# Constant matmuls in the drain of a routing stage, a new order of two VectorE operations, and a ring of 24 gathered rows

**Profile.** How to read it: one execution, slowest core, us unless ns; L and a number is a source line. 1 busy time by engine, 2 the same in 40 slices (tenths; PEclk the granted TensorE clock), 3 DMA queues, 4 the chain that set the end, 5 groups by cost and what they waited for, 6 DMA issues and landing times.

```text
span 310.6 us, 5886 instructions
## 1 busy us (share of the span) xinstructions
PE 251.6 (81%) x1753; PEld 194.2 (63%) x1753; DVE 174.8 (56%) x534; ACT 139.9 (45%) x446; POOL 203.7 (66%) x263
## 2 busy tenths in 40 slices
PE   8678999999984499989999999998697998991000
PEld 4345665666543386768888988887586876780000
DVE  1769999999966046664444444442343424420093
ACT  3479898989854346653323333323232333330000
POOL 7365766667441777558868877888788888876300
PEclk9999999999975569999999999999999999998555
DMA  7997676975441358767677777777756555554799
GB/s 236 381 354 258 216 248 205 348 239 164 142 151 46 107 158 243 220 177 161 136 176 140 156 160 155 177 160 174 161 110 151 100 86 96 94 74 53 143 384 332
DMA packets 32542, 56.45 MB, mean 182 GB/s; under 512 B 3840, under 2 KB 19200, under 8 KB 32512
## 3 DMA queue, kind: packets, MB, share of 16 engines
q1 hardware_dynamic: 21952, 38.77, 38.7%
q0 software_dynamic: 10560, 17.31, 29.9%
HBM read 39.91 MB, written 16.15 MB: 181 GB/s over the span
## 4 chain that ended last, share of the span: by engine, by line
PE 39%; DVE 19%; issue 13%; DMA 13%; POOL 7%; ACT 6%; SPq 1%; DVEq 0%; POOLq 0%; ACTq 0%
PE ps L845 13%; PE ps L833 8%; PE ps L811 8%; DMA xe<-table,index 6%; DMA sum<-probs,index 4%; DVE sbias L439 4%; PE ps L819 3%; ACT probs L617 3%; POOL sum L401 3%; POOL xe L390 3%; DVE slot_hot L498 3%; DMA wgu_sb<-sum 2%; PE ps L767 2%; PE ps L826 2%; DVE tok_sb L453 1%
## 5 line engine op out<-in xcount | busy, mean ns | idle before, releaser
L401 POOL DMA_INDIRECT sum<-probs,index x52 | 81.8, 1574 | 25.8 <-issue 14.0
L390 POOL DMA_INDIRECT xe<-table,index x64 | 63.6, 994 | 24.5 <-issue 16.2
L845 PE MATMUL ps<-tok_sb,token_hot 128*128 128x256 bf16 x576 | 70.7, 273 | 0.0
L845 PEld LDWEIGHTS ps<-tok_sb,token_hot 128*128 128x128 bf16 x576 | 56.4, 98 | 8.5
L833 PE MATMUL ps<-wgu_sb,xeT 128*128 128x192 f32 x256 | 54.5, 337 | 0.0
L670 ACT ACTIVATE probs<-ps 128x256 f32<-128x256 f32 x52 | 20.0, 384 | 73.3 <-PE ps L811 68.8
L571 DVE COPY hT<-ps 96x128 f32<-96x128 f32 x64 | 18.2, 285 | 51.1 <-PE ps L826 50.9
L833 PEld LDWEIGHTS ps<-wgu_sb,xeT 128*128 128x128 f32 x256 | 41.9, 197 | 0.1
L811 PE MATMUL ps<-wd_sb,hT 96*128 96x256 f32 x128 | 40.4, 397 | 1.5 <-DVE hT L571 0.5
L587 DVE SCALAR_TENSOR_TENSOR h<-ps,xe,sg 128x96 f32<-128x96 f32 x64 | 20.1, 315 | 35.9 <-ACT sg L684 35.9
L819 PE MATMUL ps<-ident,xe 128*128 128x128 f32 x128 | 26.6, 290 | 13.4 <-DMA xe<-table,index 13.2
(11 more groups left out here) (91 smaller groups left out, 376.6 us busy)
## 6 DMA issues: line engine op xcount, KB each, us to landing
wgu_sb<-in_wgu SPq DMA_DIRECT2D x32, 384.0 KB, 3.8
tok_sb<-in_tok SPq DMA_DIRECT2D x16, 384.0 KB, 5.3
wd_sb<-in_wd SPq DMA_DIRECT2D x32, 192.0 KB, 4.5
sum<-zeros SPq DMA_DIRECT2D x2, 2176.0 KB, 11.0
wgu_sb<-sum SPq DMA_DIRECT2D x16, 256.0 KB, 5.6
table<-row SPq DMA_DIRECT2D x16, 160.0 KB, 1.8
out_x<-tok_sb SPq DMA_DIRECT2D x8, 256.0 KB, 4.5
xe<-table,index POOLq DMA_INDIRECT x64, 3.0
```

Of the source, the lines that this page charges most:

```text
L390: pool.indirect_dma_start(xe[:, r, :], None, table, bass.IndirectOffsetOnAxis(ap=index[:, e:e + 1], axis=0)).then_inc(gathered[r], 16)
L401: pool.indirect_dma_start(sums[n], bass.IndirectOffsetOnAxis(ap=index[:, e:e + 1], axis=0), ye[:, k % YRING, :], None, compute_op=ALU.add) ...
L845: mm = pe.matmul(comb_ps(t % 2), token_hot[:, t % 2, k // PARTS, :], ye_parts[:, k // PARTS, k % PARTS, :], start=(k == 0), stop=(k == HOT ...
```

**Old kernel.**

| | us |
|---|---|
| median of 3 runs (lowest to highest) | 313.47 (312.86 to 314.04) |
| the profiled execution's own time | 312.44 |
| its span in the trace | 310.6 |
| TensorE busy | 251.6 (81%) |
| GpSimd busy | 203.7 (66%) |
| VectorE busy | 174.8 (56%) |
| ScalarE busy | 139.9 (45%) |
| mean granted TensorE clock | 0.92 |

**Reference program.**

```
x = x + xattn(layernorm(x), ctx, ctx)      # softmax(q^T k / sqrt(d)) over features, 32 batches of 64 x 256
xf = layernorm(x)                          # 2048 x 256
probs = softmax(xf @ router_weight)        # 64 experts
topw, topi = top_k(probs, 8); topw /= topw.sum()
xe = rows of xf gathered for every expert, at most CAP = 128 each
h = silu(xe @ gate) * (xe @ up)            # 256 -> 96
ye = h @ down                              # 96 -> 256
x = x + sum over the chosen experts of topw * ye
```

**Modification.** There are three parts. The ring of gathered rows has 24 places instead of 22; with it, the number of gathers ahead of the first scatter (`LEAD` + `HOT` = `XRING`). In each expert step VectorE copies the transposed activations `hT` before it computes the remainder `rest_ps` instead of behind it. In the routing, 6 further constant matmuls of 384 columns run at step 15 in the place of the scores, and 6, 5, 4 and 28 at the ends of steps 16 to 19, written to a PSUM bank of which nothing else is in use then.

```diff
-XRING = 22
+XRING = 24
@@
+SPIN_SCORES = 6
+SPIN_DRAIN = (6, 5, 4, 28)
@@
-                if ok(3) and s - 3 < HOT:
-
-                    e = s - 3
-                    dve.wait_ge(high_ready, e + 1)
-                    reused(dve, parts_ready, e, 1)
-                    dve.tensor_tensor(rest_ps, ye_ps(e), ye_parts[:, e, 0, :], ALU.subtract).then_inc(rest_ready, 1)
                 if ok(2):
                     e, a = s - 2, (s - 2) % 2
                     dve.wait_ge(hT_ready, e + 1)
                     reused(dve, ye_ready, e, 2)
                     dve.tensor_copy(hT[:, a, :], hT_ps).then_inc(hT_copied, 1)
+                if ok(3) and s - 3 < HOT:
+
+                    e = s - 3
+                    dve.wait_ge(high_ready, e + 1)
+                    reused(dve, parts_ready, e, 1)
+                    dve.tensor_tensor(rest_ps, ye_ps(e), ye_parts[:, e, 0, :], ALU.subtract).then_inc(rest_ready, 1)
@@
                 if ok(-1):
                     scores(s + 1, 0)
                     scores(s + 1, 1)
+                elif s == TILES - 1:
+                    spin(SPIN_SCORES)
                 if ok(1):
                     spin(SPIN)
@@
                     logits(s - 1)
                 if ok(0):
                     spin(SPIN)
+                elif s >= TILES:
+                    spin_late(SPIN_DRAIN[s - TILES])
+
+            def spin_late(times):
+
+                for _ in range(times):
+                    pe.matmul(ps[:, 0, 0:SPIN_COLS], ones[:, :], ones[:, :].unsqueeze(1).broadcast_to([P, SPIN_COLS // P, P]),
+                              start=True, stop=True)
```

More of the change, by code:

```diff
@@ L560, in step_e @@
                                       ).then_inc(parts_ready, 1)
+                if ok(2):
+                    e, a = s - 2, (s - 2) % 2
+                    dve.wait_ge(hT_ready, e + 1)
+                    reused(dve, ye_ready, e, 2)
+                    dve.tensor_copy(hT[:, a, :], hT_ps).then_inc(hT_copied, 1)
                 if ok(3) and s - 3 < HOT:
@@ L566, in step_e @@
                     dve.tensor_tensor(rest_ps, ye_ps(e), ye_parts[:, e, 0, :], ALU.subtract).then_inc(rest_ready, 1)
[L567 to L571, removed]
                 if s >= COMB - 2 and (s - COMB + 2) % TURN == 0 and (s - COMB + 2) // TURN < TILES:
```

**Estimate beforehand.** TensorE's clock was taken to slow the expert stage's start and GpSimd to set the end from the first scatter on. 313.5 - 4.9 - 0.3 = 308.3, taken as 308.8 us for tail waits; range 306.0 to 312.3.

**After the run.** The edit saved 0.57% of the run time.

The changed kernel takes 311.16 us (median of 20 runs, 308.97 to 312.27) against 313.16 us for the kernel before (20 runs, 309.66 to 314.97). The ratio is 0.9943, with a 95% interval from 0.9918 to 0.9968: faster by 2.0 us (1.8 by the ratio), where about 4.7 us were forecast. The profiled execution took 311.6 us, with a span of 309.9.

The account below looks back on a forecast made before the run.

Parts of the forecast that it names:

- The forecast of 4.9 us for the expert stage: Expert stage: GpSimd's idle 4.9 us, 129.7 to 134.65, filled by two 1.25 us gathers and an earlier expert 12.
- Behind the first scatter GpSimd has the same work less two gathers: From the first scatter on, GpSimd sets the end, so nearly the whole 4.9 us should reach it.
- half a microsecond at the tail: At the tail: 308.8 us taken instead of the summed 308.3, for some waits that may come back.
- The new VectorE order was counted as nothing: Expert steps: VectorE's loop takes 1.82 us with 0.15 us of waiting; copy enters it, gain counted 0.
- The clock would stay up and give 3.4 us: Start of expert stage: with TensorE's clock up, expert 12 is ready at about 131.2 us instead of 134.6.
- three to four slow steps of 0.95 us each: First expert steps: 2.8 us at the lower clock against 1.82 later; each saves about 0.95, together 3.4 us.
- The prediction had them end ahead of the first gathered row at 105.4: Drain: last 28 constant matmuls run from 100.0 to about 104.5 us, just ahead of TensorE's first gathered row.
- The drain would give 0.3 us: Drain, ahead of the expert stage: faster matrix products give perhaps 0.3 us.
- The gap ahead of the first scatter could be filled from both sides: GpSimd's 4.9 us gap: two more gathers fill it up to 132.3, the earlier expert 12 removes the rest.

**Why the prediction was wrong on the size, and what the runs showed.**

The direction was right and the time of 311.16 us lies inside the range given. The gain was forecast at about 4.7 us and came out at 2.0. The main cause of the measured gain is the constant matmuls, which kept TensorE's clock up in the drain and in most of the first expert steps: with them alone the kernel took 310.82 us against 312.51 for the kernel before in the same series, a ratio of 0.9954 (0.9923 to 0.9985). The ring alone gave 0.9977 (0.9946 to 1.0007), and the new VectorE order alone 1.001 (0.9969 to 1.0052), a difference that its interval doesn't resolve. The three multiply to 0.994, the measured 0.9943.

The forecast of 4.9 us for the expert stage was made of two gathers less behind the first scatter, 2.5 us, and of a first scatter about 2.4 us earlier. In the profiled executions the stretch from first to last scatter shrank by 0.42 us, and that from first gather to first scatter by 0.83 (1.86 by the clock and 0.10 ahead of the first scatter, less 1.13 by VectorE's order). Point by point:

- **Behind the first scatter GpSimd has the same work less two gathers, so nearly all of the 4.9 us for which it had stood idle ahead of that scatter should reach the end: this step failed, and it is the largest error.** It put the waits between scatters at nothing, but for half a microsecond at the tail, and GpSimd doesn't issue without a break. Each scatter waits for the landing of the one two before it, which adds to the same sum. In the profiled executions before and after, the waits beyond the usual 0.3 us behind the first scatter grew from 5.25 to 7.65 us, which takes back 2.4 of the 2.6 us of two gathers. With the ring alone they were 7.17 us, and first to last scatter took 154.2 us instead of 155.1. With the scatters spread over four sums, two of which were left out of the result, the waits were gone, and the same two places shortened that stretch by 2.67 us, from 149.65 to 146.98. So a gather taken from between scatters exposes the wait that it had covered. The Trainium skill, "DMA: Bandwidth & Descriptors", section "Anatomy of one DMA — SWDGE (gpsimd) path", says that the fixed cost of such a transfer lies mostly in the confirmation that its last byte has landed, and not in its set-up; the traces agree that the landing is what costs here. It came 3.7 to 5.8 us behind a scatter's start in the kernel before (median 3.9), of which GpSimd was busy issuing for 1.6, and the scatter that waited started 0.7 to 1.4 us behind that, by the chains of waits. That is longer than the about 2 us that the page gives for the fixed part; how it divides into moving the data and confirming it, no trace shows.

- **The new VectorE order was counted as nothing: wrong by 1.13 us ahead of the first scatter.** The prediction saw that the copy of the transposed activations enters the loop and that only 0.15 us of waiting was there to cover it, but took no sum of it: 0.28 us less 0.15 is 0.13 a step. Each step grew from 1.82 to 1.94 us, in every trace with the new order and in none without it. From expert 2 to expert 12 that is 19.42 instead of 18.29 us. These are the operations of one loop in the kernel before (timeline: start us, us, what):

```profile
121.97 0.28 DVE L571 COPY hT<-ps 96x128 f32<-96x128 f32 x1
122.10 0.38 ACT L679 ACTIVATE tok_sb<-ps 128x256 bf16<-128x256 f32 x1 [0.23 <-DVE ps L566]
122.38 0.24 ACT L684 ACTIVATE sg<-ps 128x96 f32<-128x96 f32 x1
122.66 0.32 DVE L587 SCALAR_TENSOR_TENSOR h<-ps,xe,sg 128x96 f32<-128x96 f32 x1 [0.41 <-ACT sg L684]
122.89 0.41 DVE L559 TENSOR_TENSOR tok_sb<-ps,tok_sb 128x256 bf16<-128x256 f32 x1
```

  And these in the changed kernel, between its remainders at 116.51 and 118.45 us:

```profile
116.96 0.38 ACT L681 ACTIVATE tok_sb<-ps 128x256 bf16<-128x256 f32 x1 [0.84 <-DVE ps L573]
117.24 0.24 ACT L686 ACTIVATE sg<-ps 128x96 f32<-128x96 f32 x1
117.52 0.32 DVE L589 SCALAR_TENSOR_TENSOR h<-ps,xe,sg 128x96 f32<-128x96 f32 x1 [0.59 <-ACT sg L686]
117.75 0.41 DVE L561 TENSOR_TENSOR tok_sb<-ps,tok_sb 128x256 bf16<-128x256 f32 x1
118.24 0.29 DVE L567 COPY hT<-ps 96x128 f32<-96x128 f32 x1
```

  Before, the copy ran while VectorE would have waited for ScalarE (0.41 us left of that wait); now VectorE waits 0.59 us there and copies afterwards. The distance from third part to remainder was 0.56 us with the wait of 0.15 in it and is now 0.70. The releaser has changed too: before, the remainder waited for TensorE's output product by way of ScalarE, now it waits for nothing, and the loop through VectorE and ScalarE alone sets the step. With the old order put back, the rest of the change kept, the step was 1.82 us, expert 12's output product followed expert 2's after 18.25 us instead of 19.42, and the kernel took 309.91 us, 0.9924 (0.9892 to 0.9956), which by the ratios is 0.6 us less than with the new order.

- **The clock would stay up and give 3.4 us: right in kind, the term too large.** In the changed kernel the granted clock was 1.00 from 105 to 110 us, where it had been 0.50. The Trainium skill, "TensorE: Matmul & The Clock Gate", section "What's actually happening", says that the low clock is the resting state and that activity lifts it; the traces agree, with 0.50 and 1.00 in that stretch. But from the first gather to the output product of expert 2 only 1.86 us were gained, not 3.4. The prediction took three to four slow steps of 0.95 us each. In the kernel before there are three, by the starts of the gate and up products: 2.84, 2.77 and 2.77 us. In the profiled execution of the changed kernel with the old order, whose clock was at 1.00 throughout the drain and the first expert steps, they take 2.70, 1.67 and 1.67 us: the first step hardly follows TensorE's clock, because TensorE waits in it for VectorE's product of the activations (1.07 us), and 2.3 us are gained in all. The changed kernel's own execution lost 0.5 us of that: its clock was at 0.50 from about 98.8 to 102.2 us, so the last 28 constant matmuls took 5.98 us instead of the expected 4.5 (4.73 with the clock up), and held the first transposition until 105.42 us. The prediction had them end ahead of the first gathered row at 105.4; in the kernel before, TensorE began on that row at 104.23 us, 3.35 us behind the first gather, and in the changed one 4.75 us behind it.

- **The drain would give 0.3 us: too small.** It gave 1.18 us, most of it in the last attention product, which the kernel before ran with its clock at 0.50 (from about 87 to 90 us) and the changed one at 1.00. First that of the kernel before, then that of the changed one, in the timeline of TensorE:

```profile
87.91 1.98 PE L711 MATMUL ps<-probs,vT 128*64 128x256 f32 x8
```

```profile
88.51 1.08 PE L713 MATMUL ps<-probs,vT 128*64 128x256 f32 x8
99.60 5.98 PE L801 MATMUL ps<-ones 128*128 128x384 f16 x28
```

  The second line is the last 28 constant matmuls; in the kernel with the old order put back they were

```profile
98.74 4.73 PE L801 MATMUL ps<-ones 128*128 128x384 f16 x28
```

  The three traces with the constant matmuls have 16.86 or 16.87 us from the last row maximum to the first gather, the five without them 17.5 to 18.0.

- **The gap ahead of the first scatter could be filled from both sides: right, but not with this order.** It went from 4.92 to 1.64 us. With the old order put back it was 0.30 us, that is none. That execution also had the better clock; with the changed kernel's clock about 1.64 - 1.17 = 0.5 us would be left, by estimate.

The profiled executions aren't equally typical. The one with the old order has the highest mean granted clock of its 12 runs, 0.953, and that of the changed kernel, 0.935, is near the lowest of its 20 (0.934 to 0.949). Among these 20, the six with a clock of 0.936 or less have a median of 311.66 us, and the six with 0.945 or more one of 310.5. Differences between two single traces hold such differences of the clock too, and the ratios of many runs are what the parts are worth.

What stays open: how much of the 1.13 us of the new order reaches the end, since the ratios with and without it have overlapping intervals (0.6 us with the rest of the change, 0.3 us alone, neither resolved); and 0.76 us that the changed kernel's profiled execution takes longer from the last scatter to the end. The traces with the ring of 24 and two sums have 21.2 to 21.9 us there, the three with 22 places 20.9. In this pair 0.42 us of it is the landing of the last scatter, 5.43 instead of 5.01 us. It wasn't tested why.

**What to carry to other kernels.**

An engine that issues one long operation after another with gaps of 0.3 us looks bound by its own issues, but before work is taken from it, add up how close the next wait is. Here gathers of 1.3 us stood between scatters that wait for landings. Taking two of them away, and nothing else, shortened the stretch of the scatters by 0.9 of 2.6 us while the waits were there, and by all of it once they were gone. When two operations of an in-order engine change places, write down the loop that goes through them and add the moved one to it; 0.15 us of waiting can't cover a copy of 0.28 us. And when two traces are compared, measure stretches between marks that both have, and look at the clock in each: the spans of one single trace of each kernel differ by 0.7 us here, the medians of 20 runs by 2.0.

**What the runs showed of the hardware.**

The time until a scatter has landed limited two alternating sums: behind the last gather, a scatter started 4.4 to 5.4 us behind the one two before it (277.76 to 282.30 and 284.98 to 289.73 in the kernel before, 278.58 to 283.81 in the changed one), and 3.7 us behind it where four sums took turns. When the granted clock falls and comes back is not fixed by the program: with the same instructions on TensorE the clock rose behind 114 us in the kernel before and at about 111 us in the kernel with VectorE's new order alone. Among the three kernels with the constant matmuls it fell from 107 to 110 us in the one with these alone, from about 98.8 to 102.2 us in the changed one, and not at all in the one with the old order put back.
